# Turning x tile by tile between V's products, and closing fc2's last two steps in one PSUM group

**Profiler page.** One profiled execution on the slowest core, in us unless ns is written; L12 is line 12 of the kernel. 1 busy time (PEld: TensorE's weight loads), 2 busy tenths in 40 slices (PEclk: granted clock), 3 DMA queues, 4 the chain that ended last, 5 costly groups with the idle time before them and its releaser, 6 DMA issues.

```text
span 2252.7 us, 33319 instructions; the slowest of 8 cores (2217.7 to 2252.7 us)
## 1 busy us (share of the span) xinstructions
PE 2178.7 (97%) x11729; PEld 1163.4 (52%) x11729; DVE 1070.0 (47%) x1696; ACT 524.2 (23%) x762; POOL 649.8 (29%) x426
## 2 busy tenths in 40 slices
PE   4999999999999999999999999999999999999997
PEld 3666676677677654444444444444444444444443
DVE  6544533633633534705546454544434444444437
ACT  2232332432423421221111111121111212111112
POOL 1033633643634742311121312121112222211113
PEclk8778999999999999999999999999999999999998
DMA  6147965965976896433142424224333434322153
GB/s 191 38 110 200 229 163 141 247 172 136 254 201 151 216 276 178 161 110 129 71 168 85 169 85 153 90 102 147 121 117 94 145 117 147 111 100 88 54 172 122
DMA packets 99842, 324.33 MB, mean 144 GB/s; under 512 B 9520, under 2 KB 16992, under 8 KB 98656
## 3 DMA queue, kind: packets, MB, share of 16 engines
q1 hardware_dynamic: 95072, 313.81, 46.7%
q10 hardware_dynamic: 4608, 8.39, 1.0%
HBM read 236.15 MB, written 86.01 MB: 143 GB/s over the span
## 4 chain that ended last, share of the span: by engine, by line
PE 87%; DMA 4%; DVE 4%; ACT 2%; issue 1%; POOL 1%; DVEq 0%; SPq 0%; POOLq 0%; ACTq 0%
PE PS L1313 26%; PE PS L1314 26%; PE PS L1315 26%; PE PS L1413 3%; DMA w_sc<-RH 2%; PE PS L1420 2%; PE PS L1375 1%; PE PS L1397 1%; PE PS L1383 1%; DMA RW<-xt 1%; DMA RW<-wo 1%; POOL RH L680 1%; PE PS L1468 1%; DVE RW L787 0%; ACT RH L1142 0%
## 5 line engine op out<-in xcount | busy, mean ns | idle before, releaser
L1313 PE MATMUL PS<-RW,RX 128*128 128x512 bf16 (+1 forms) x1536 | 533.6, 347 | 2.3 <-ACT RH L1152 1.8
L1314 PE MATMUL PS<-RW,RX 128*128 128x512 bf16 (+1 forms) x1536 | 533.3, 347 | 0.0
L1315 PE MATMUL PS<-RW,RX 128*128 128x512 bf16 (+1 forms) x1536 | 533.3, 347 | 0.0
L1020 DVE TENSOR_TENSOR RX<-PS,RX 128x512 f32<-128x512 f32 x360 | 247.4, 690 | 358.6 <-PE PS L1315 357.3
L719 POOL TENSOR_TENSOR RW<-RW 128x512 bf16<-128x512 f32 x128 | 157.5, 1232 | 890.6 <-ACT RW L1285 890.6
L1313 PE MATMUL PS<-RH,RW 128*128 128x512 bf16 x896 | 339.6, 379 | 1.0 <-ACT RH L1180 1.0
L1314 PE MATMUL PS<-RH,RW 128*128 128x512 bf16 x896 | 339.6, 379 | 0.0
L1315 PE MATMUL PS<-RH,RW 128*128 128x512 bf16 x896 | 339.6, 379 | 0.0
L1279 ACT ACTIVATE RW<-RW,b1s 128x512 f32<-128x512 f32 x128 | 92.4, 722 | 957.7 <-DVE RW L1040 957.7
L1313 PE MATMUL PS<-RX,RW 128*128 128x512 bf16 x768 | 298.3, 388 | 8.8 <-DVE RX L807 5.4
L1314 PE MATMUL PS<-RX,RW 128*128 128x512 bf16 x768 | 298.1, 388 | 0.0
(11 more groups left out here) (121 smaller groups left out, 2115.9 us busy)
## 6 DMA issues: line engine op xcount, KB each, us to landing
RW<-w_sc SPq DMA_DIRECT2D x32, 1792.0 KB, 10.4
RX<-w_sc SPq DMA_DIRECT2D x32, 1024.0 KB, 6.1
RW<-fq SPq DMA_DIRECT2D x47, 512.0 KB, 10.8
RW<-fs SPq DMA_DIRECT2D x47, 512.0 KB, 12.8
w_sc<-RH SPq DMA_DIRECT2D x20, 896.0 KB, 7.0
w_sc<-RW SPq DMA_DIRECT2D x12, 896.0 KB, 6.1
w_sc<-RH SPq DMA_DIRECT2D x20, 512.0 KB, 6.0
RH<-fq SPq DMA_DIRECT2D x17, 512.0 KB, 8.3
```

The costliest lines, as they stand in the source:

```text
L1020: vector.tensor_tensor(z, src, z, ALU.add).then_inc(zev, 1)
L1313: tensor.matmul(out, lh, rh_, start=start, stop=False)
L1314: tensor.matmul(out, lh, rl, start=False, stop=False)
L1315: return tensor.matmul(out, ll, rh_, start=False, stop=stop)
```

**Old kernel.**

| what | value |
|---|---|
| time, three runs | 2263.22 us median (2240.91, 2263.22, 2543.84) |
| profiled execution: its time / its span | 2254.29 us / 2252.7 us |
| cores in it | 2217.7 to 2252.7 us |
| TensorE busy | 2178.7 us, 97% of the span, 11729 matmuls |
| VectorE / ScalarE / GpSimd busy | 47% / 23% / 29% |
| chain that ended last | TensorE 87%, DMA 4%, VectorE 4%, ScalarE 2% |
| line 1020, VectorE add of an fc2 tile, 360 | 690 ns each |
| line 1468, transposes of x, 128 | 421 ns median |

**Computes.**

```python
xn = layernorm(x)                                # rows of 1024, eps 1e-5
# attention: phi = softplus + 1e-6, 16 heads of 64, running sums over time
q, k, v = phi(xn @ Wq.T), phi(xn @ Wk.T), xn @ Wv.T
num[t] = q[t] @ sum_s<=t k[s] v[s]^T ;  den[t] = q[t] . sum_s<=t k[s] + 1e-6
s = (num / den) @ Wo.T
# feed-forward on xn, weights int32 with one scale per 128 rows
h = layernorm(xn) * gamma + beta
z = silu(h @ w1 + b1) @ w2 + b2                  # 1024 -> 4096 -> 1024
out = x + s * silu(xn + 0.5 * z)
```

**Patch.** A block of x is turned row tile by row tile: piece j holds half of row tile j // 2 (four of the eight 128-column groups), and it waits for that row tile alone; its high and low parts are written as four strips. Odd row tiles are scaled by ScalarE, even ones by VectorE. The first block's roots are made in two pairs. Block 1 is turned between V's first tiles, blocks 2 and 3 between products in units 0 and 1. The identity has a semaphore of its own, and ScalarE loads a table ahead. In fc2's last two steps, the tiles of step 30 no longer stand in step 31: each output tile gets its six products of step 30 and its six of step 31 in one PSUM group, with one add behind both.

```diff
-def turn_bank(b, kt):
-    return 3 + (8 * b + kt) % 5 if b < 2 else [3, 4, 6, 7][kt % 4]
+def turn_bank(b, j):
+    return 3 + (8 * b + j) % 5 if b < 2 else [3, 4, 5, 3, 4, 5, 2, 3][j]
...
+        def piece(b, j, lo):
+            a = b * 8192 + 4096 * (j % 2)
+            o = 512 * lo + 128 * (j // 2)
+            return XB[:, a:a + 4096].rearrange("r (k w) -> r k w", w=1024)[:, :, o:o + 128]
+        def turned(b, j):
+            return bank(turn_bank(b, j)).rearrange("r (k w) -> r k w", w=128)
...
 @block.sync
+            sync.dma_start(out=ident[:], in_=identf).then_inc(ldi, 16)
             load_chunk(0)
             load_chunk(1)
+            load_x_rows(1)
             sync.dma_start(out=mask[:], in_=maskw).then_inc(ldc, 16)
...
 @block.vector
+            def row_roots(b, t0=0, n=4):
+                vector.wait_ge(lse, b + 2 if b else t0 // 2 + 1)
+                newton(cols(LT, 0, t0, n), cols(AV, b, t0, n), cols(LT, 2, t0, n),
+                       cols(NW, b, t0, n))
+                for tt in range(t0 + 1, t0 + n, 2):
                     i = 4 * b + tt
-                    xn = rt(b, tt)
-                    vector.tensor_scalar(xn, xn, MV[:, 2 * i:2 * i + 1],
-                                         NW[:, 8 * b + tt:8 * b + 1 + tt],
-                                         ALU.subtract, ALU.mult).then_inc(hrw, 1)
+                    vector.scalar_tensor_tensor(
+                        LT[:, 24 + i // 2:25 + i // 2], MV[:, 2 * i:2 * i + 1], -1.0,
+                        NW[:, 8 * b + tt:8 * b + 1 + tt], ALU.mult, ALU.mult)
+                vector.drain()
+                vector.engine_nop().then_inc(nwd, 1)
+            def row_scale(b, tt):
+                i = 4 * b + tt
+                xn = rt(b, tt)
+                vector.tensor_scalar(xn, xn, MV[:, 2 * i:2 * i + 1],
+                                     NW[:, 8 * b + tt:8 * b + 1 + tt],
+                                     ALU.subtract, ALU.mult).then_inc(hrw, 1)
...
+            def x_lo(b, j0, j1):
+                for j in range(j0, j1):
+                    vector.wait_ge(xhi, 8 * b + j + 1)
+                    vector.tensor_tensor(piece(b, j, 1), turned(b, j), piece(b, j, 0),
                                          ALU.subtract).then_inc(xlo, 1)
...
+            row_sums(0, 0)
+            row_sums(0, 1)
+            row_vars(0, 0, 2)
+            row_sums(0, 2)
+            row_roots(0, 0, 2)
+            row_scale(0, 0)
+            row_sums(0, 3)
+            row_vars(0, 2, 2)
+            x_lo(0, 0, 2)
+            row_roots(0, 2, 2)
+            row_scale(0, 2)
+            x_lo(0, 2, 8)
+            for tt in range(4):
+                row_sums(1, tt)
+            row_vars(1)
             vector.wait_ge(ldc, LDC)
             min_q(0)
+            row_roots(1)
+            row_scale(1, 0)
             max_q(0)
+            row_scale(1, 2)
             min_k(0)
+            x_lo(1, 0, 2)
             max_k(0)
-            x_lo(1)
-            row_stats(2)
-            for b in range(3):
-                row_keep(b)
+            x_lo(1, 2, 8)
+            for tt in range(4):
+                row_sums(2, tt)
+            row_vars(2)
+            row_roots(2)
+            row_scale(2, 0)
+            row_scale(2, 2)
...
+                if u == 1:
+                    row_roots(3)
+                    row_scale(3, 0)
+                    row_scale(3, 2)
                 states(u)
...
                p_dequant(u, 0)
+                if u < 2:
+                    x_lo(u + 2, 0, 2)
+                    p_dequant(u, 1)
+                    x_lo(u + 2, 2, 4)
                 divide(u)
-                p_dequant(u, 1)
+                if u < 2:
+                    x_lo(u + 2, 4, 8)
+                else:
+                    p_dequant(u, 1)
                 if nu < NU:
                     min_k(nu)
                     max_k(nu)
                 o_lo(u)
-                if u < 2:
-                    x_lo(u + 2)
                 if u == 0:
-                    row_norm(3)
-                    row_keep(3)
+                    for tt in range(4):
+                        row_sums(3, tt)
+                    row_vars(3)
+                if u == 1:
+                    for b in range(4):
+                        row_keep(b)
...
-                    if g >= 1:
+                    if 1 <= g < NST - 1:
                         for k in z_after(r):
                             z_add(g - 1, k)
...
-                z_add(NST - 1, k)
-                if k >= 2:
-                    g_mul(k - 2)
-            g_mul(14)
+                z_add(NST - 2, k)
+                if k >= 1:
+                    g_mul(k - 1)
             g_mul(15)
...
 @block.scalar
+            def row_scale(b, tt):
+                i = 4 * b + tt
+                scalar.wait_ge(nwd, b + 2 if b else tt // 2 + 1)
+                xn = rt(b, tt)
+                scalar.activation(xn, xn, AF.Identity, bias=LT[:, 24 + i // 2:25 + i // 2],
+                                  scale=NW[:, 8 * b + tt:8 * b + 1 + tt]).then_inc(hra, 1)
+            def x_hi(b, j0, j1):
+                for j in range(j0, j1):
+                    scalar.wait_ge(thd, 8 * b + j + 1)
+                    scalar.copy(piece(b, j, 0), turned(b, j)).then_inc(xhi, 1)
...
+            root(0, 0, 2)
+            row_scale(0, 1)
+            x_hi(0, 0, 2)
             split_hi(0)
+            root(0, 2, 2)
+            x_hi(0, 2, 4)
+            row_scale(0, 3)
+            x_hi(0, 4, 6)
             split_hi(1)
-            x_hi(0)
-            root(1)
+            x_hi(0, 6, 8)
             split_hi(2)
             split_hi(3)
+            root(1)
             soft(qmn, 0, TQ_O, 0, qln)
+            row_scale(1, 1)
+            row_scale(1, 3)
+            v_out(0, 0)
             soft(kmn, 0, TK_O, 0, kln)
-            x_hi(1)
-            for tt in range(4):
-                v_out(0, tt)
-                if tt == 1:
-                    root(2)
+            x_hi(1, 0, 2)
+            v_out(0, 1)
+            x_hi(1, 2, 5)
+            v_out(0, 2)
+            x_hi(1, 5, 8)
+            v_out(0, 3)
...
+                if u < 2:
+                    x_hi(u + 2, 0, 2)
                 if nv:
                     v_out(v, 2)
+                if u < 2:
+                    x_hi(u + 2, 2, 4)
                 for ci in SPLIT[u]:
                     split_hi(ci)
-                if u == 0:
-                    root(3)
                 if nv:
                     v_out(v, 3)
+                if u < 2:
+                    x_hi(u + 2, 4, 8)
                 if nu < NU:
                     soft(kmn, 0, TK_O, nu, kln)
                 if u == NU - 1:
                     wo_out(0)
                 o_hi(u)
-                if u < 2:
-                    x_hi(u + 2)
...
-                scalar.wait_ge(zev, 16 * (NST - 1) + e + 1)
+                scalar.wait_ge(zev, 16 * (NST - 2) + e + 1)
...
 @block.tensor
-            def turn_x(b):
-                tensor.wait_ge(hrw, 4 * b + 4)
-                for kt in range(8):
-                    n = 8 * b + kt - (5 if b < 2 else 4)
-                    if n >= 0:
-                        tensor.wait_ge(xlo, n + 1)
-                    for tt in range(4):
+            def turn_x(b, j0, j1):
+                for j in range(j0, j1):
+                    tt = j // 2
+                    if tt % 2 == 0:
+                        tensor.wait_ge(hrw, 2 * b + tt // 2 + 1)
+                    else:
+                        tensor.wait_ge(hra, 2 * b + tt // 2 + 1)
+                    if b < 2:
+                        if 8 * b + j >= 5:
+                            tensor.wait_ge(xlo, 8 * b + j - 4)
+                    elif j < 2:
+                        tensor.wait_ge(aev, 2 * (b - 2) + 2)
+                    elif j == 2:
+                        tensor.wait_ge(kne, b - 1)
+                    elif j < 6:
+                        tensor.wait_ge(xlo, 8 * b + j - 2)
+                    elif j == 6:
+                        tensor.wait_ge(vev, 4 * (b - 1) + 4)
+                    else:
+                        tensor.wait_ge(xlo, 8 * b + 4)
+                    for k in range(4):
+                        kt = 4 * (j % 2) + k
                         inst = tensor.transpose(
-                            bank(turn_bank(b, kt), 128 * tt, 128),
+                            bank(turn_bank(b, j), 128 * k, 128),
                             rt(b, tt)[:, 128 * kt:128 * kt + 128], ident[:])
                     inst.then_inc(thd, 1)
-            tensor.wait_ge(ldc, LDC)
-            turn_x(0)
+            tensor.wait_ge(ldi, 16)
+            turn_x(0, 0, 8)
...
-            turn_x(1)
             for tt in range(4):
                 proj_v(0, tt)
+                if tt < 3:
+                    turn_x(1, *[(0, 2), (2, 5), (5, 8)][tt])
...
+                if u < 2:
+                    turn_x(u + 2, 0, 2)
                 if nv:
                     proj_v(v, 2)
+                if u < 2:
```

(141 more changed lines are left out.)

11 lines of the change are left out of this document (removed).

**Predicted.** TensorE was taken as full in between but waiting for VectorE's row work at start and end. Terms of 2, 8, 7 and 10 us took 2254.3 to 2227, and 7 us of clock gave 2220 us, 8 times in 10 between 2196 and 2246.

**Effect.** Run time went down by 1.7%.

The changed kernel takes 2205.43 us (median of six runs, 2203.47 to 2211.77). The ratio to the kernel before is 0.9832, with a 95% interval of 0.9802 to 0.9862, so before stood at 2205.43 / 0.9832 = 2243 us in the same comparison: 38 us less, 1.7%. In some executions, of either kernel, the cores of one die or of both ran at a lower granted clock and the time was longer, 2543.84 us for one; such executions are left out of every ratio here.

The account below looks back on a forecast made before the run.

Parts of the forecast that it names:

- First block: Start: turning tile by tile with half the scaling on ScalarE starts TensorE earlier, despite VectorE's two root chains; 2 us.
- Block 1 among V's tiles: Start, second block: V's products put between its turns remove TensorE idle in 40:50 and 50:60; 8 us, an estimate.
- Units 0 and 1: Turns that stood alone at the unit's end go among products; twice 3.5 us of idle saved, so 7 us.
- Clock: Core 2, 35 us behind core 1 at a lower mean clock, gets 7 us back with fewer gaps early.
- End: Tail after TensorE's last product, 16.6 us: twelve products a tile and one add instead of two save 10 us.
- some 6.5: End: what is left is one tile's add, Silu, multiply, add and store, some 6.5 us.
- with twelve products for a tile VectorE keeps up: End: twelve products take 2.6 us a tile, with one add instead of two, so VectorE keeps pace.
- within 2%: Whole kernel: time within 2% of before, chance 0.67, beside 0.30 for faster and 0.03 for slower by over 2%.
- The strongest way to the other side: Denser start holds a core's clock near 0.75 for 200 us more: 50 us lost against 27 gained, 2277 us.

Follow-up runs that it names:

- the old kernel with smaller transfers: Kernel before, fc2's scales loaded in full only for each place's first chunk, 64 of 1024 columns for the others; 2231.12 us, ratio 0.9962.

**Why the direction was right, and which sizes were off.**

The time fell by 1.7% (ratio 0.9832), and the main cause is that TensorE no longer stands still ahead of unit 2 while VectorE and ScalarE prepare x. With the new start alone the kernel took 0.9878 of the time of before, 27 us less, and with the new end alone 0.9969, 7 us less. Their product is 0.985.

The sum of the prediction had five terms: 2 us at the first block, 8 us where block 1 is turned, 7 us in units 0 and 1, 10 us at the end, and 7 us of clock. It was taken off the profiled execution's 2254.3 us and gave 2220 us. The measured time is 15 us below that. The step that failed most is the last one, the clock: the 35 us by which core 2 lay behind core 1 were put down in part to the gaps, and the slowed execution was taken as the start of the sum. The kernel before took 2243 us in the comparison, 11 us less than that execution. The other 4 us are the terms: 34 us said, 38 measured.

The traces of the new start alone and of the new end alone, from one chip, give the sizes at the start (means of eight cores):

- First block: said 2 us, measured 3.8 us. On core 4 the first product starts at 31.49 us with the old start and at 27.89 us with the new. That VectorE's row work, with two chains of roots, eats most of the earlier start was right: the first transpose starts at 14.4 and not 24.0 us, but the products follow 13 us behind it.
- Block 1 among V's tiles: said 8 us, and 8.8 us of idle time went between the first product and unit 0's scores. The gain there is 11.7 us, since the same matmuls also took 2.9 us less. With block 1 turned ahead of V's tiles again, but row tiles and shared scaling kept, this stretch is 7.0 us longer than with the whole new start, and the kernel lost 6.5 us. So the place among V's tiles is some 7 us. The rest goes mainly to the shorter wait for block 1's scaling (0.90 against 5.16 us on core 4), which row tiles and scaling on two engines give together; no run parts the two.
- Units 0 and 1: said 7 us, and 7.0 us of idle time went. The gain is 12.0 us, since the same matmuls took 5.0 us less. With the turns put back at the end of the units, units 0 and 1 took 73.1 us and not 64.0 on core 0.
- Clock: said 7 us, from core 2's 35 us. Where the gaps went the same matmuls took 7.9 us less, at a granted clock of 0.99 to 1.00 and not 0.89 to 0.93. That 7 and 7.9 lie so near is luck: the matmuls became shorter on cores that never had the slowdown of core 2, and most of it comes only with the waits. In the kernel before with the gaps filled by useless products the clock was 1.00 from 30 to 110 us on core 4, yet unit 2 came only 2.7 us earlier and the time was 0.999 (0.9957 to 1.0022) of before, because the waits end when VectorE and ScalarE are done. Core 2's slowdown is another thing: a granted clock of 0.81 for some 160 us on four cores of that one execution. It was absent from eight other profiles, among them two with the whole old start (the new end alone, and the old kernel with smaller transfers), and came once more on one die of the run with the units' turns put back. Nothing in these profiles ties it to the order of the work.
- End: said 10 us, measured 7 us. TensorE's last product is 9.0 us ahead of the end with the new end, not "some 6.5". The step that failed is "with twelve products for a tile VectorE keeps up": that holds for twelve tiles, but the last four have their products of step 30 behind them already and end every six products, 1.3 us apart. The multiply then takes 1.35 to 1.66 us beside GpSimd's adds, and VectorE takes up the last tile at 2203.43 us, 2.2 us after its last product (2201.2 us).

The terms as measured make 3.8 + 11.7 + 12.0 + 7 = 34.5 us, near the 38 us of the total (31 to 44 by its interval). The chance put on "within 2%" (0.67) fits what came, a gain of 1.4% to 2.0%; but a sum of 34 us is itself the forecast of a gain, and the prediction should have said so outright.

The strongest way to the other side, a clock held near 0.75 for 200 us more by a denser start, did not come: the granted clock stayed at 0.90 or above on every core of the changed kernel's profile in every stretch of 50 us up to 300 us, and on the mean of the longer ones behind.

What stays open: what brings the clock of 0.81, how block 1's gain parts between row tiles and shared scaling, and, for want of a ratio of all eight cores, the exact price of the units' turns in the total (9 us to unit 2 on core 0, some 13 us in the time of four cores, across two chips).

**What to carry to other kernels.**

Where a saturated engine waits on preparatory work of others, put products that are ready among the steps of that work: the gain was still there 650 us later, since that engine is full from there on. Idle time is only part of what a wait costs: here 15.8 us of idle time went, and the same matmuls took 7.9 us less at the higher granted clock that came with it. Measure a term by where the next fixed event (first product, a unit's scores, last product) starts. And before a sum is taken off a profiled execution, compare its clocks by core with those of a typical run.

**What the runs showed of the hardware.**

Some of VectorE's operations take twice as long beside GpSimd. Scaling a row tile of 128 x 1024 (line 787 before, 814 after; durations min/median/max in ns) on core 4, the kernel before:

```profile
L787 DVE TENSOR_SCALAR RW<-RW,MV,NW x8: 799/1702/2678, 16.1 to 45.3; 128x1024 f32<-128x1024 f32 x8
```

and the changed kernel:

```profile
L814 DVE TENSOR_SCALAR RW<-RW,MV,NW x4: 807/812/814, 13.5 to 40.0; 128x1024 f32<-128x1024 f32 x4
```

In the kernel before the scaling of block 0 (four row tiles, 16.10 to 22.75 us) ran beside GpSimd's split of the first weights (16.11 to 20.76 us); in the changed kernel GpSimd starts that work at 18.20 us, between the two scalings of block 0. A good part of the start's gain may be this, which no run isolates. The end shows the same, on the multiply (two operands in SBUF) and the add of an fc2 tile (one in PSUM, one in SBUF); VectorE's timeline of core 4 of the changed kernel:

```profile
2198.10 0.68 DVE L1103 TENSOR_TENSOR RW<-RW,RH 128x512 f32<-128x512 f32 x1
2198.79 0.69 DVE L1067 TENSOR_TENSOR RW<-PS,RW 128x512 f32<-128x512 f32 x1
2199.40 1.35 DVE L1103 TENSOR_TENSOR RW<-RW,RH 128x512 f32<-128x512 f32 x1
...
2201.28 1.44 DVE L1103 TENSOR_TENSOR RW<-RW,RH 128x512 f32<-128x512 f32 x1
...
2205.01 1.66 DVE L1103 TENSOR_TENSOR RW<-RW,RH 128x512 f32<-128x512 f32 x1 [0.30 <-ACT RW L1386]
```

and GpSimd's in the same stretch:

```profile
2198.93 1.27 POOL L757 TENSOR_TENSOR RW<-RW,RH 128x512 f32<-128x512 f32 x1 [1.32 <-DVE RW L1103]
2200.90 1.27 POOL L757 TENSOR_TENSOR RW<-RW,RH 128x512 f32<-128x512 f32 x1 [0.69 <-DVE RW L1103]
2204.86 1.26 POOL L757 TENSOR_TENSOR RW<-RW,RH 128x512 f32<-128x512 f32 x1 [2.69 <-DVE RW L1103]
```

Even a multiply of 4 elements a row is hit: line 763 in the chain of the changed kernel takes 1.80 us beside the GpSimd split of 18.20 to 20.32 us, and 0.16 us at 12.30 us, without it. Each multiply that falls on a GpSimd add (1.27 us) takes 1.35 to 1.66 us, the one that does not 0.68 us, and the add from PSUM beside GpSimd keeps its 0.69 us. Each of the three ends 0.55 us behind the GpSimd add beside it, and the multiply of 4 elements 0.01 us behind the split, as if it stood until GpSimd was done. The row sums, with one tensor in SBUF, are not hit: 0.68 us at 27.73 us, beside a split of 26.07 to 30.28 us. The Trainium skill, page "SBUF — State Buffer", section "Who interferes with whom", says that VectorE and GpSimd share one pair of ports as an exclusive lock, which a VectorE operation with two SBUF inputs takes against a GpSimd operation that reads SBUF; that one with at most one SBUF input, outside the two-port modes, does not; and that tensor_scalar, which the scaling is, can enter such a mode. The trace agrees, with 1.35 to 1.66 against 0.68 us for two inputs, and 0.69 and 0.68 us for one; that the scaling ran in such a mode no run here shows.
